# Feed-forward layer with router weights on the inner activations, and the attention loop written out

## The diff under test

The hardware loops become loops of the program that writes the kernel, in the attention and in the feed-forward layer, on all engines. In the feed-forward layer the router weights multiply the SiLU of the gate product, on GpSimd, before it meets the up product; so all down products and the bias of a batch are summed in one PSUM region, which VectorE reads once with the output gate. For this, the weights of a batch are transposed to rows, stored to DRAM and loaded again, spread over all 128 partitions. The logits are made from rounded operands: the high part and the remainder of the router matrix stand side by side in one stationary of 128 columns, and the two results are added after the transposition. The bias becomes one rounded matmul, with the parts of weights and biases stacked along the contraction. Logits, ranks and weights of the next batch are now formed within the batch before it, and the last two down products of a batch follow within the next batch. The shared experts' remainders move from GpSimd to VectorE. The diff, cut to its core:

```diff
@@ -213,7 +213,7 @@
                     step(k * (2 * H) + (at + h), h, b, n, before=k * (2 * H) + (at + h - 1) if h else b * H - 1, **ends)
 
             batch(0, 0, 0, 0, first=True)
-            with eng.Fori(0, (B - 2) // 2) as k:
+            for k in range((B - 2) // 2):
                 for n in (1, 0):
                     batch(k, k * 2 + (2 - n), n, (2 - n) * H)
             batch(0, B - 1, 1, HEADS - H, last=True)
...
-    UP, HID, DOWN = NS + 2 * NE, NS + NE, NE + 1
+    UP, HID, DOWN, FRONT = NS + 2 * NE, NS + NE, NE + 1, 3
     ROUTE = 9
-    Y_BANK = (4, 6)
-    LOGIT_T_BANK, LOGIT_BANK, WEIGHT_T_BANK = 2, 3, 6
+    LAG = 3
+    G_BANK, U_BANK, F_BANK, MISC = 0, 2, 4, (6, 7)
+
+    W_HI, W_LO, W_HI2, W_RAW = 0, NG, 4 * NG, 5 * NG
+    W_COLS = 6 * NG
+    STACK = W_RAW
+
+    w_dram = nc.dram_tensor("w_dram", [B, NE, SEQ], F32).ap()
...
+            def spread_weights(b):
+                sp.wait_ge(w_rows_ready, b * 2 + 2)
+                sp.dma_start(w_dram[b], w_rows[W_RAW:W_RAW + NE, :]).then_inc(w_stored, DMA_INC)
+                if b >= 2:
+                    sp.wait_ge(weighted, (b - 1) * NE)
+                sp.wait_ge(w_stored, b * DMA_INC + DMA_INC)
+                for k in range(2):
+                    at = slice(k * NE // 2, (k + 1) * NE // 2)
+                    sp.dma_start(wb[b % 2][:, at, :], w_dram[b:b + 1, at, :].to_broadcast([P, NE // 2, SEQ]))\
+                      .then_inc(wb_loaded[k], DMA_INC)
...
+            def weigh(b, n):
+                pool.wait_ge(wb_loaded[2 * n // NE], b * DMA_INC + DMA_INC)
+                pool.wait_ge(silu_done, b * HID + NS + n + 1)
+                pool.tensor_tensor(gated[:, n % LAG, :], gated[:, n % LAG, :], wb[b % 2][:, n, :], ALU.mult)\
+                    .then_inc(weighted, 1)
...
+            def route_exp(b):
+                act.wait_ge(shifted_ready, b + 1)
+                act.activation(weight[:], shifted[:], ACT.Exp).then_inc(weight_exp, 1)
+
+            def route_rows(b):
+                act.wait_ge(w_rows_psum, b + 1)
+                if b >= 1:
+                    act.wait_ge(down_psum, (b - 1) * DOWN + 1)
+                    act.wait_ge(w_stored, b * DMA_INC)
+                act.activation(w_rows[:], psum[0:W_COLS, MISC[0], :], ACT.Copy).then_inc(w_rows_ready, 1)
+                act.activation(w_stack[0:STACK, :], psum[0:STACK, MISC[0], :], ACT.Copy).then_inc(w_rows_ready, 1)
...
+            def silu(b, n):
+                act.wait_ge(up_psum, b * UP + NS + 2 * n + 1)
+                if b * NE + n >= LAG:
+                    act.wait_ge(glu_done, b * NE + n - LAG + 1)
+                act.activation(gated[:, n % LAG, :], psum[:, G_BANK + n % 2, :], ACT.Silu,
+                               bias=b_gate[:, n:n + 1]).then_inc(silu_done, 1)
+
+            def hi(b, n):
+                act.wait_ge(glu_done, b * NE + n + 1)
+                if b * NE + n >= LAG:
+                    at = b * NE + n - LAG
+                    act.wait_ge(down_psum, at // NE * DOWN + at % NE + 2)
+                act.activation(hid[n % LAG][0][:], hid32[:, n % 2, :], ACT.Copy).then_inc(hid_hi, 1)
...
+                dve.wait_ge(weight_ready, b * 3 + 1)
+                if b >= 1:
+                    dve.wait_ge(w_rows_psum, b)
+                raw = w_cols[:, :, W_RAW:W_RAW + NE]
+                dve.tensor_tensor(raw, kept[:, :, 0:NE],
                                   inv_total[:].rearrange("p (t i) -> p t i", i=1).to_broadcast([P, NT, NE]),
                                   ALU.mult).then_inc(weight_ready, 1)
+                dve.wait_ge(weight_ready, b * 3 + 2)
+                dve.tensor_copy(w_round[:], raw).then_inc(weight_ready, 1)
+                dve.wait_ge(weight_ready, b * 3 + 3)
+                dve.tensor_copy(w_cols[:, :, W_HI:W_HI + NE], w_round[:]).then_inc(w_cols_ready, 1)
+                dve.tensor_copy(w_cols[:, :, W_HI2:W_HI2 + NE], w_round[:]).then_inc(w_cols_ready, 1)
+                dve.tensor_tensor(w_cols[:, :, W_LO:W_LO + NE], raw, w_round[:], ALU.subtract).then_inc(w_cols_ready, 1)
...
             def glu(b, n):
                 dve.wait_ge(up_psum, b * UP + NS + 2 * n + 2)
-                dve.wait_ge(silu_done, b * HID + NS + n + 1)
-                dve.scalar_tensor_tensor(out=hid32[:, n % 2, :], in0=psum[:, 2 + n % 2, :], scalar=b_up[:, n:n + 1],
-                                         in1=gated[:, n % 2, :], op0=ALU.add, op1=ALU.mult).then_inc(glu_done, 1)
-
-            def add_expert(b, n):
-
-                if n == 0:
-                    dve.wait_ge(f_read, b + 1)
-                    dve.wait_ge(weight_ready, b * 2 + 2)
...
-                    else:
-                        last = dve.scalar_tensor_tensor(out=f[:, t, :], in0=src[:, t, :], scalar=w, in1=f[:, t, :],
-                                                        op0=ALU.mult, op1=ALU.add)
-                last.then_inc(summed, 1)
...
+            def gate_output(b):
+                dve.wait_ge(down_psum, b * DOWN + DOWN)
...
                 for k in range(2):
...
+                    at = slice(k * NT // 2, (k + 1) * NT // 2)
+                    gate = gates[:, b:b + 1, D:2 * D].to_broadcast([P, NT // 2, D])
+                    last = dve.tensor_tensor(y[:, at, :], f[:, at, :], gate, ALU.mult)
+                last.then_inc(f_read, 1)
...
+            dve.wait_ge(consts, 4)
+            dve.wait_ge(small_loaded, len(small) * DMA_INC)
+            dve.tensor_copy(wg2[:].rearrange("p c n -> p (c n)"), zeros[:, 0:DC * P]).then_inc(small_split, 1)
+            dve.tensor_copy(b_stack[:], zeros[:, 0:D]).then_inc(small_split, 1)
+            dve.tensor_copy(w_stack[:], zeros[:]).then_inc(small_split, 1)
+            dve.tensor_copy(b_round[:], b_raw[:]).then_inc(small_split, 1)
+            dve.wait_ge(small_split, 4)
+            dve.tensor_copy(wg2[:, :, 0:NG], wg[:]).then_inc(small_split, 1)
+            dve.tensor_copy(b_stack[0:W_HI2, :], b_round[0:W_HI2, :]).then_inc(small_split, 1)
+            dve.tensor_tensor(b_stack[W_HI2:STACK, :], b_raw[W_HI2:, :], b_round[W_HI2:, :], ALU.subtract).then_inc(small_split, 1)
+            dve.wait_ge(small_split, 5)
+            dve.tensor_tensor(wg2[:, :, NG:2 * NG], wg[:], wg2[:, :, 0:NG], ALU.subtract).then_inc(small_split, 1)
...
+            for b in range(1, B):
+                lo(b - 1, NE - 1)
+                for m in range(NS):
+                    shared_lo(b, m)
+                gate_output(b - 1)
+                glu(b, 0)
+                if b + 1 < B:
+                    logits_read(b + 1)
+                lo(b, 0)
+                glu(b, 1)
+                if b + 1 < B:
+                    ranks(b + 1)
+                lo(b, 1)
+                if b + 1 < B:
+                    weights(b + 1)
+                glu(b, 2)
+                lo(b, 2)
+                if b + 2 < B:
+                    layer_norm_statistics(b + 2)
+                glu(b, 3)
+                lo(b, 3)
+                if b + 2 < B:
+                    layer_norm_apply(b + 2)
+                glu(b, 4)
+                lo(b, 4)
+                glu(b, 5)
+            lo(B - 1, NE - 1)
+
+            dve.wait_ge(down_psum, B * DOWN)
+            dve.wait_ge(y_free, (B - 1) * DMA_INC)
             dve.wait_ge(xres_loaded, B * DMA_INC)
             for k in range(2):
                 at = slice(k * NT // 2, (k + 1) * NT // 2)
                 gate = gates[:, B - 1:B, D:2 * D].to_broadcast([P, NT // 2, D])
-                dve.tensor_tensor(y[:, at, :], f[:, at, :], gate, ALU.mult).then_inc(last_gated, 1)
-                dve.wait_ge(last_gated, k + 1)
+                dve.tensor_tensor(y[:, at, :], f[:, at, :], gate, ALU.mult).then_inc(f_read, 1)
...
+            def logits(b):
+                if b >= 1:
+                    pe.wait_ge(ht_split, b)
+                for c in range(DC):
+                    for m in range(2):
+                        last = pe.matmul(psum[:, MISC[0], :], wg2[:, c, :], ht[b % 2][m][:, c, :],
+                                         start=c == 0 and m == 0, stop=c == DC - 1 and m == 1)
+                last.then_inc(logit_t_psum, 1)
...
+            def shared_down(b):
+                pe.wait_ge(shid_split, b * NS + NS)
+                pe.wait_ge(w_rows_ready, b * 2 + 2)
+                if b == 0:
+                    pe.wait_ge(down_split, 2)
+                else:
+                    pe.wait_ge(f_read, b)
+                for t in range(NT):
+                    for m in range(NS):
+                        split_product(f[:, t, :], lambda s: shid[m][s][:, t * P:(t + 1) * P],
+                                      lambda k: down[k][:, NE + m, :], t % 2 == 0 and m == 0, False, skip=True)
+                    last = pe.matmul(f[:, t, :], w_stack[:, t * P:(t + 1) * P], b_stack[:], start=False, stop=False,
+                                     skip_group_check=True)
+                last.then_inc(down_psum, 1)
+
             def down_product(b, n):
```

(137 more changed lines are left out.)

343 lines of the change are left out of this document (146 added, 197 removed).

## What the kernel has to compute

```python
def attn(x, W_Q, W_K, W_V, W_O):
    q = jnp.einsum('bsd,hed->bhse', x, W_Q)
    k = jnp.einsum('bsd,hed->bhse', x, W_K)
    v = jnp.einsum('bsd,hed->bhse', x, W_V)
    scores = jnp.einsum('bhse,bhme->bhsm', q, k) / math.sqrt(128)
    scores = jnp.where(causal, -1e9, scores)
    z = jnp.einsum('bhsm,bhme->bhse', jax.nn.softmax(scores, axis=-1), v)
    return jnp.einsum('bhse,hde->bsd', z, W_O)

def ffn(x, ...):                      # E = 8 router columns, n = 6 experts, H = 128
    gate = xf @ Wg + bg
    vals, ids = jax.lax.top_k(gate, n)
    masked = jnp.full_like(gate, -jnp.inf).at[rows, ids].set(vals)
    w = jax.nn.softmax(masked, axis=-1)[:, :n] * routed_mask
    g = jnp.einsum('td,ndh->tnh', xf, Wgate) + bgate
    u = jnp.einsum('td,ndh->tnh', xf, Wup) + bup
    h = jax.nn.silu(g) * u
    eo = jnp.einsum('tnh,nhd->tnd', h, Wdown) + bdown
    routed_out = jnp.einsum('tnd,tn->td', eo, w)
    share = jax.nn.silu(xf @ Ws_up + bs_up) @ Ws_down + bs_down
    return routed_out + share

mod = silu(c) @ wmod                  # shifts, scales and gates sa, ca, ga, sb, cb, gb
h = layernorm(x) * (1 + ca) + sa
x = x + ga * attn(h)
h = layernorm(x) * (1 + cb) + sb
x = x + gb * ffn(h)
```

## Baseline

| | us |
|---|---|
| median of 3 runs (lowest to highest) | 1641.2 (1635.52 to 1641.44) |
| the profiled execution | 1638.11 |
| its span in the trace | 1636.4 |
| TensorE busy | 1562.9 (96%) |
| VectorE busy | 1129.8 (69%) |
| GpSimd busy | 1005.4 (61%) |
| ScalarE busy | 906.6 (55%) |

### One profiled run, no edit

The page is one execution under the profiler, slowest core; times in us unless marked ns, Lnnn a source line. Parts: engine busy times, 40 slices in busy tenths (PEclk is TensorE's granted clock), DMA queues, the critical chain, the costliest instruction groups (busy, mean ns, idle before and its releaser), DMA issues. The chain is left out here.

```text
span 1636.4 us, 30592 instructions
## 1 busy us (share of the span) xinstructions
PE 1562.9 (96%) x9464; PEld 1374.0 (84%) x9464; DVE 1129.8 (69%) x2996; ACT 906.6 (55%) x1905; POOL 1005.4 (61%) x979
## 2 busy tenths in 40 slices
PE   7899999999999999999999999999999699999997
PEld 5788998899888988988898899889988577777776
DVE  5577676767775766676567666766767477777776
ACT  4665565665665566656565665655666344444442
POOL 3887777678676767776677677767767322222220
PEclk9999999999999999999999999999999899999999
DMA  6544545444444544454445445544454401111101
GB/s 244 168 154 142 180 147 163 142 146 151 145 135 135 164 136 137 148 163 133 147 142 155 129 145 156 158 130 146 149 164 129 126 16 38 38 38 38 38 26 39
DMA packets 170135, 207.94 MB, mean 127 GB/s; under 512 B 12023, under 2 KB 167678, under 8 KB 169726
## 3 DMA queue, kind: packets, MB, share of 16 engines
q1 hardware_dynamic: 169982, 206.12, 40.2%
HBM read 113.80 MB, written 92.27 MB: 126 GB/s over the span
## 5 line engine op out<-in xcount | busy, mean ns | idle before, releaser
L326 POOL TENSOR_SCALAR probs<-probs,inv_sum 128x512 f32<-128x512 f32 (+3 forms) x512 | 264.5, 539 | 309.1 <-DVE inv_sum L554 309.1
L403 ACT ACTIVATE probs<-probs,neg_max 128x512 f32<-128x512 f32 (+3 forms) x512 | 282.0, 552 | 258.8 <-DVE neg_max L547 258.2
L313 POOL TENSOR_TENSOR pt_lo<-pt_lo,pt_hi 128x1280 fp32r<-128x1280 f32 x128 | 378.4, 2956 | 19.5 <-ACT pt_hi L378 19.0
L523 DVE STREAM_TRANSPOSE blocks<-probs 128x384 f32<-128x384 f32 (+2 forms) x640 | 235.8, 414 | 2.5 <-POOL probs L326 2.3
L547 DVE CUSTOM_DVE_ANT_0 probs<-psum,mask 128x512 f32<-128x512 f32 (+3 forms) x512 | 222.4, 485 | 18.6 <-PE psum L600 15.6
L378 ACT ACTIVATE pt_hi<-pt_lo 128x1280 fp32r<-128x1280 f32 x128 | 163.0, 1274 | 123.5 <-DMA pt_lo<-p_dram 123.1
L600 PE MATMUL psum<-ht_hi,ws_hi 128*128 128x512 f32 x512 | 202.8, 396 | 0.0
L600 PE MATMUL psum<-kt_hi,qt_hi 128*128 128x512 f32 (+3 forms) x512 | 173.7, 339 | 30.3 <-DVE v_lo L573 16.7
L600 PE MATMUL psum<-ht_lo,ws_hi 128*128 128x512 f32 x512 | 202.3, 395 | 0.0
L600 PE MATMUL psum<-ht_hi,ws_lo 128*128 128x512 f32 x512 | 202.1, 395 | 0.0
L529 DVE TENSOR_TENSOR z_lo<-psum,z_hi 128x512 fp32r<-128x512 f32 x128 | 87.6, 684 | 138.4 <-ACT z_hi L384 138.4
(11 more groups left out here) (151 smaller groups left out, 4000.3 us busy)
## 6 DMA issues: line engine op xcount, KB each, us to landing
p_dram<-blocks SPq DMA_DIRECT2D x128, 640.0 KB, 3.1
pt_lo<-p_dram SPq DMA_DIRECT2D x512, 160.0 KB, 3.0
xin<-in_x SPq DMA_DIRECT2D x8, 512.0 KB, 4.5
xres<-in_x SPq DMA_DIRECT2D x8, 512.0 KB, 4.9
x_dram<-y SPq DMA_DIRECT2D x8, 512.0 KB, 4.1
xin<-x_dram SPq DMA_DIRECT2D x8, 512.0 KB, 3.9
xres<-x_dram SPq DMA_DIRECT2D x8, 512.0 KB, 4.3
wqk<-in_wqk SPq DMA_DIRECT2D x1, 3584.0 KB, 18.2
```

The costliest lines, as they stand in the source:

```text
L313: pool.tensor_tensor(flat[1], flat[1].bitcast(F32), flat[0], ALU.subtract).then_inc(pt_split, 1)
L326: pool.tensor_scalar(row, row, inv_sum[:, t:t + 1], 1.0, ALU.mult, ALU.mult).then_inc(p_norm, 1)
L403: act.activation(row, row, ACT.Exp, bias=neg_max[:, t:t + 1], scale=-1.0, accum_out=row_sum[:, t:t + 1]).then_inc(p_exp, 1)
L523: dve.transpose(blocks[:, :, first:first + 3 * (count - 1) + 1:3, :].rearrange("p c j q -> p j c q"), probs[:, at:at + count * P].rearrang ...
```

## Forecast, written ahead of the run

The prediction took TensorE to set the pace in both stages, with a serial per-expert path nearly equal to it. Batches 32, first batch -8, tail 2 and attention 6 gave 32 us saved: 1609 us, between 1592 and 1628.

## Measured

Run time went down by 2.5%.

The changed kernel takes 1597.8 us (median of 4 runs, 1591.9 to 1600.6) against 1641.0 us for the kernel before on the same chip: a ratio of 0.975, with a 95% interval from 0.972 to 0.978. It is faster by 43 us.

A forecast was written before the change was run, and what follows sets the result against it.

The forecast's parts named there:

- TensorE sets the batch, and needs 34 us when it need not wait: Feed-forward batch: TensorE sets the pace; its matmuls at their measured distances, 32.2 us, plus 1.7 us of transposes, make about 34 us.
- I take 36 us a batch, not 34: Feed-forward batch: a serial path of about 3.8 us per expert nearly equals TensorE's 4.2 us; 8 times 4 = 32 us saved.
- The float32 logits and bias shrink by about 3 us of a batch: Feed-forward batch: float32 logits (1.81 us) and bias matmuls (4 times 0.69 us) shrink by about 3 us.
- The rest was waiting, on the router's weights above all, and on VectorE: Feed-forward batch of 39.95 us: the remaining saving was waiting; VectorE loses 24 expert sums and 2 shared sums per batch.
- The attention, 6 us: Attention loop written out: two 2.5 us TensorE stops go, with some waits around them; 5 to 7 us saved.
- The first batch, 8 us lost: Feed-forward start: constants are rounded before the logits, and weights travel through DRAM before any expert is gated; 8 us lost.
- The tail, 2 us saved: End of the feed-forward layer: the tail loses the expert and shared sums; 2 us saved.

## Review

### Why the prediction was right, and where its terms were off

The main cause of the 43 us is the feed-forward batch, 34.22 us instead of 39.95. Of these 5.73 us, 3.54 are TensorE's own work, made shorter in the bias and the logits, and 2.19 are a wait for the router's weights (in two runs that removed the wait from the kernel before, a batch took 37.76 us). Eight batches give 45.8 us, and 3.2 us more because no batch is lengthened by a lower clock any more. Writing out the attention's loop gives 12.4 us, and the start and the end of the layer take some 20 us back. The forecast of 1609 us was near 1597.8 in part by luck: the gains of the batches and of the attention were forecast 17 and 6 us too small, and the loss in the first batch 14 us too small, and these errors partly cancel.

- **TensorE sets the batch, and needs 34 us when it need not wait: right.** The forecast added up the matmuls at their distances to 34 us. The trace shows 34.22 us with TensorE busy for all of them. Putting the bias back to float32 in the changed kernel made a batch 1.21 us longer, and rounding it in the kernel before made one 1.21 us shorter, without any new wait.
- **The step that failed: "I take 36 us a batch, not 34".** The forecast held that the new path over SiLU, GpSimd's multiply, gating, rounding and remainder, 3.8 us for an expert, nearly equals TensorE's 4.2 us and so slows the batch, and it gave 32 us to the eight batches. The length was about right, 4.36 us in the trace; the overlap was wrong. While one expert goes through the path, TensorE works on the others, and the tile is ready 1.43 us before TensorE needs it, so the length of the path doesn't set the pace. With unread work on VectorE that made it busy for 9 us more, a batch still took 34.8 us; with 14 us more it took 39 us. The batches gave 46 us, and 3 us more from the clock.
- **The float32 logits and bias shrink by about 3 us of a batch: right in sum.** It is 3.54 us, the distance between 37.76 us (the kernel before without its wait) and 34.22 us. The bias gives 2.76 us of it, and the logits, 0.92 instead of 1.81 us, cover the rest. But less than half of the bias's part is the number format (0.30 to 0.32 us of 0.69 us a tile); the rest lies between 7 and 128 contraction rows, which the weight loads in the trace point to and no run changed alone. That the parts add up to 34.22 us is arithmetic; no run joined them in the kernel before.
- **The rest was waiting, on the router's weights above all, and on VectorE: right for the weights, not for VectorE's sums.** The wait was worth 2.19 us of a batch and a lower clock in some of them. In the kernel before, cutting GpSimd's output products to a few columns, with the ranking left in place, removed the wait and 19 us; leaving the ranking out removed 20 us. So the ranking was late because of GpSimd, and not because of VectorE's sums. In the changed kernel it runs a batch ahead, where a comparison takes 0.42 us instead of 2.63.
- **The attention, 6 us: too small.** The forecast counted the two stops of 2.5 us and a little. Writing out this loop alone, in the kernel before, was worth 12.4 us. The batches with a jump in them were 5.4 and 3.1 us longer than the others; behind the first stop TensorE ran 5.9 us at half clock. Some 4 us are not explained.
- **The first batch, 8 us lost: far too small.** The trace gives about 22 us, 12 of them as waits (19.4 instead of 7.4 us) and most of the rest at a lower clock (0.83 instead of 0.95 on average); 1.6 us are a wait for the last expert's tile at the very end. TensorE waits 6.5 us for the constants that VectorE rounds first, where the kernel before waits 4.4 us. It waits 5.9 us for the next batch's layer norm, which stands in VectorE's queue behind the first ranking and a weight remainder of 2.3 us, and 5.2 us for the first experts' tiles. After each of these it runs at 1.2 GHz for some us: 512-column matmuls start 0.43 us apart, not 0.23. The forecast counted the way of the weights through DRAM and no clock. That way was not what the first expert waited for: the loads, issued from 1307.0 us on, had landed by some 1313 us, and GpSimd came to the expert at 1316.54 us, behind its remainder of the next batch's layer norm (2.38 us). This split is read from the trace alone; no run undid a part of it.
- **The tail, 2 us saved: right.** From the last matmul's start to the end it is 5.7 us instead of 7.8.

The granted clock in the slow stretches is the lower of two levels, 1.2 GHz, with matmuls of 512 columns 0.43 us apart instead of 0.23. The Trainium skill, "TensorE: Matmul & The Clock Gate", section "What's actually happening", says that the clock has these two states and follows how busy TensorE was; the trace agrees, with the slow stretches behind waits of TensorE. But not each wait was followed by one: behind the second 2.5 us stop of the attention's loop the granted clock stayed at 1.00.

### What to carry to other kernels

Before loading or relieving an engine, look at what runs beside its slow instances: one VectorE comparison took 0.42 us or 2.63 us depending on GpSimd, and cutting GpSimd's work beside it was worth as much as removing the ranking. A serial path as long as the slowest engine's work on one item need not slow that engine, as long as it has other items to work on: compare the end of the path with the moment its result is needed. Price a small matmul by the distance between its neighbours' starts and not by its own row: a 7-row one between 128-row ones cost some 0.4 us more than one padded to 128 rows with zeros. When a pipeline looks one batch ahead, its first batch pays, in waits and in the clock behind them, and these want a term each.

### What the hardware showed that was not expected

- A VectorE operation can last as long as a GpSimd one beside it: 2.63 us against 0.42 us for a 128x256 comparison of two operands in SBUF, and up to 2.49 us against 0.41 us for a 128x256 scaling from SBUF. The sums of the kernel before, with one operand in PSUM, were not held up: four of 128x256 took 1.65 us beside a GpSimd operation of 2.38 us, and none of 160 took more than 0.48 us. The Trainium skill, "SBUF — State Buffer", section "Who interferes with whom", says that GpSimd shares a pair of ports with VectorE, that an operation with two SBUF inputs or in a two-port mode needs it, and that it is held for a whole instruction; the rows agree.
- Waits of 1.7 to 1.8 us at the same place in each batch of the kernel before were followed by a stretch at half the clock in two of six batches (41.6 us instead of 39.95). With the bias rounded, which leaves the wait as it was, it was four of six batches (40.3 us instead of 38.74), and it was none in the two runs that removed the wait. That the wait is needed for it is shown by its removal; why only some batches had the slow stretch is open.
- A matmul over 7 rows between matmuls over 128 rows had its weight load start with it and not ahead of it, and so had the matmul behind it; an output tile took 1.21 us with it and 0.84 us with 128 rows.
- The jump of the attention's loop stopped TensorE for 2.5 us where nothing else was waited for, and the batch around it lost 5.4 us or 3.1 us, with or without a stretch at half clock behind it. The feed-forward layer's loop showed no such stop: written out, a batch was 0.13 us shorter.
